# Attention experts: softmax sums moved by DMA, query and key projections as three float32r products, a new order for every engine

## The chip, the cores and the metric

One core of a Trainium2 chip. The metric is the device time of one launch of the whole kernel, in microseconds (us).

## What is computed

The kernel is a block of four sublayers on `x` of 4 batches x 512 tokens x 256 features. The change touches the second: eight experts, each a full self-attention with 16 heads of 16, weighted by a gate per token and summed.

```python
def expert_step(acc, params):
    qw, qb_, kw, kb_, vw, vb_, ow, ob_, g = params
    q = (x @ qw.T + qb_).reshape(B, S, H, Dh).transpose(0, 2, 1, 3)
    k = (x @ kw.T + kb_).reshape(B, S, H, Dh).transpose(0, 2, 1, 3)
    v = (x @ vw.T + vb_).reshape(B, S, H, Dh).transpose(0, 2, 1, 3)
    scores = jnp.einsum('bhqd,bhkd->bhqk', q, k) * scale
    p = jax.nn.softmax(scores, axis=-1)
    o = jnp.einsum('bhqk,bhkd->bhqd', p, v)
    o = o.transpose(0, 2, 1, 3).reshape(B, S, E) @ ow.T + ob_
    return (acc + o * g[..., None], None)
```

## The kernel before

`expert_stage` works on 32 *pairs* m (expert m // 4, batch m % 4). One *round* is the work between the same points of two successive pairs, and in it the steps of several pairs are interleaved. The steps of one pair, with the line of their main instruction:

- `project` (L1127): queries and keys of 128 features at a time (a = 0 to 3: two halves c, queries and keys w), float32 matmuls of 256 columns into the shared PSUM bank `SH`, 16 in a pair, cut into four *pieces* each. ScalarE then writes a float32r copy (`parts`, L1208) and a float32 copy (`raw`, L1210), and GpSimd the difference of the two (L1388). SyncE copies both by DMA (L941, `move_split`, 12 DMAs of 128 KB for each half c) into `qs` and `ks`, where a head's 48 rows are three blocks of 16: high and low parts, so that one float32r product of 48 rows has float32 accuracy.
- `maxima` (L1062, 32 steps): a *pair of heads'* scores as two float32r matmuls of 512 columns on the upper and the lower half of the array, then a row maximum on VectorE (L1256). `row_max` (L1107) transposes the maxima, ScalarE copies them (L1230), SyncE moves them (L952) into two more rows of `qs`.
- `attend` (L1074, 32 steps): the scores again, transposed and with the maximum subtracted, then an exponential on ScalarE (L1195). `maxima` and `attend` share three slots of two PSUM banks.
- `values` (L1092, 16 steps): probabilities times values, four heads at once in four column groups of the array, float32; 17 columns of weights, the 17th of ones, which gives the sum of the softmax. The weights are `vs[P, TB, HE, DH + 1]`, the result lies in the PSUM bank `OUT`. `evacuate` (L1238) copies it to `out_sb`.
- `turn_out` (L1100, 4 steps of 4 transposes) turns tokens to rows, VectorE inverts the sums (L1275) and multiplies (L1278), `turn_norm` (L1116, 2 steps of 4 transposes) turns back, ScalarE adds the bias of the values (L1244) into `onT`.
- `project_v` (L1139, 8 matmuls) makes the values, `add` (L1154, 8 matmuls) the output projection, which VectorE adds to `x` times the gate (L1289).

The order is written out by hand in `PLAN`: 64 gaps between the 32 `maxima` and 32 `attend` steps of a round, and the other steps in some of them, each with the pair that it works on ("ahead"). All engines run through the same list (`round_steps`, class `Rounds`), each taking the steps it has work in; a step's wait on an engine holds up everything behind it on that engine. SyncE has one queue: its waits (`move_split` on GpSimd, `move_max` on ScalarE, the loads of weights) hold up every later DMA. GpSimd has nothing but 128 subtractions here. `parts` has a buffer for each of the four a, `raw` two.

Of the kernel before, what the change touches and what calls it, by code (L numbers as in the profile page):

```python
# [593 lines left out]
def gelu_stage(nc, t, io, name, o, w_out):  # L594
# [104 lines left out]
PLAN = {  # L699
    0: (("values", -1, 13), ("turn_out", -1, 2),),  # L700
    1: (("values", -1, 14),),
    2: (("values", -1, 15),),
    3: (("evacuate", -1, 3),),
    4: (("project_v", 1, 0, 0),),
    5: (("project_v", 1, 0, 1),),
    7: (("project_v", 1, 0, 2), ("project_v", 1, 0, 3),),
    9: (("turn_out", -1, 3),),
    10: (("values", 0, 0),),
    11: (("turn_norm", -1, 1),),
    13: (("values", 0, 1),),  # L710
    14: (("project", 2, 0, 0),),
    15: (("project", 2, 0, 1), ("project", 2, 0, 2),),
    17: (("project", 2, 0, 3),),
    20: (("values", 0, 2), ("add", -1, 0, 0), ("add", -1, 0, 1),),
    21: (("add", -1, 0, 2),),
    22: (("add", -1, 0, 3),),
    25: (("values", 0, 3), ("evacuate", 0, 0), ("row_max", 0, 1),),
    27: (("values", 0, 4),),
    28: (("turn_out", 0, 0),),
    29: (("values", 0, 5),),  # L720
    30: (("project_v", 1, 1, 0),),
    31: (("project_v", 1, 1, 1),),
    32: (("project_v", 1, 1, 2), ("project_v", 1, 1, 3),),
    33: (("values", 0, 6),),
    34: (("add", -1, 1, 0), ("add", -1, 1, 1),),
    35: (("add", -1, 1, 2), ("add", -1, 1, 3),),
    37: (("values", 0, 7), ("evacuate", 0, 1),),
    38: (("project", 2, 1, 0), ("project", 2, 1, 1),),
    40: (("project", 2, 1, 2), ("project", 2, 1, 3),),
    43: (("values", 0, 8), ("project", 2, 2, 0),),  # L730
    44: (("project", 2, 2, 1),),
    46: (("project", 2, 2, 2),),
    47: (("project", 2, 2, 3),),
    49: (("values", 0, 9),),
    50: (("turn_out", 0, 1),),
    53: (("row_max", 1, 0),),
    54: (("values", 0, 10),),
    55: (("turn_norm", 0, 0),),
    56: (("values", 0, 11),),
    58: (("evacuate", 0, 2), ("project", 2, 3, 0), ("project", 2, 3, 1),),  # L740
    61: (("project", 2, 3, 2), ("project", 2, 3, 3),),
    62: (("values", 0, 12),),
}


def round_steps(n):

    at = {gap: [(kind, n + ahead, *arg) for kind, ahead, *arg in jobs if 0 <= n + ahead < PAIRS]  # L750
          for gap, jobs in PLAN.items()}

    def put(gap, kind, a):
        at.setdefault(gap, []).append((kind, None, a))

    if n == -2:
        for b in range(B):
            put(41, "route_hidden", b)
        put(63, "route_norm", None)
    if n == -1:  # L760
        for b in range(B):
            put(0, "route_turn", b)
        put(0, "route_logits", None)
        for i in range(PICKS):
            put(0, "route_pick", i)
        for b in range(B):
            put(4 + 2 * b, "route_gates", b)
        for j in range(T // 2):
            put(12 + 4 * j, "route_bias", j)
    steps = []  # L770
    for i in range(STEPS):
        steps += at.get(2 * i, [])
        steps += [("maxima", n + 1, i)] * (0 <= n + 1 < PAIRS)
        steps += at.get(2 * i + 1, [])
        steps += [("attend", n, i)] * (0 <= n < PAIRS)
    return steps
# [20 lines left out]
def score_tile(a):  # L797

    g, k, p = a // (2 * TB), a % (2 * TB) // 2, a % 2
    return g, k, p  # L800


def pair_slot(kind, m, a):

    if kind == "maxima" and m == 0:
# [958 lines left out]
```

## Time and profile before

| | |
|---|---|
| median of 3 runs | 2587.96 us (2587.85 to 2589.83) |
| the profiled execution | 2589.3 us, its span 2587.5 us |
| mean granted TensorE clock | 0.972 |
| busy share: PE, DVE, ACT, POOL | 95%, 65%, 60%, 9% |
| expert stage in the span | from about 175 to about 2270 us |

PE is TensorE's matmuls, PEld its weight loads, DVE VectorE, ACT ScalarE, POOL GpSimd, SP SyncE (SPq its DMA issues). A matmul's end is modelled, so on PE the time from one start to the next says more than an instruction's own time. Clock 1.00 is 2.4 GHz.

### The profile page before, as it was taken

Reading aid. Unit: us, or ns where it says so; the run is one execution under the profiler, and the core shown is the slowest. Engines: PE = TensorE matmul, PEld = TensorE weight load, DVE = VectorE, ACT = ScalarE, POOL = GpSimd, SP = SyncE. Lnnn points to the kernel's source line nnn. Section 1 sums busy time; section 2 is a strip of 40 time slices with the busy share of each in tenths; the row PEclk is TensorE's granted clock in tenths of the full one; section 3 lists DMA queues with packets and bytes.
Section 4 is the critical chain, followed back from the end, with each engine's and each line's share of the span. In section 5 each row is a group of like instructions: output and inputs, shape, how many; then the busy total and the mean of one; then the engine's idle time right before and its main releaser. Section 6 shows DMA issues by size and latency. Waiting matters only on the chain. (4 is left out here: it accounts for less than half of the span.)

```text
span 2587.5 us, 34643 instructions
## 1 busy us (share of the span) xinstructions
PE 2463.2 (95%) x13524; PEld 1201.9 (46%) x13524; DVE 1684.6 (65%) x2271; ACT 1563.6 (60%) x1962; POOL 244.6 (9%) x192
## 2 busy tenths in 40 slices
PE   6978999999999999999999999999999999867999
PEld 3765344444444444444444444444444443346788
DVE  5746766667677667666667666666676677277332
ACT  2431566666666666666666666666666666735543
POOL 2410000000000000000000000000000000003000
PEclk9986899999999999999999999999999999988999
DMA  1023444434344434344334434343443333010000
GB/s 64 1 39 48 59 58 59 55 51 64 55 58 54 66 53 60 51 63 55 51 50 63 55 51 55 59 55 51 55 59 50 51 50 51 2 50 1 1 17 17
DMA packets 71009, 123.04 MB, mean 48 GB/s; under 512 B 15160, under 2 KB 15552, under 8 KB 70464
## 3 DMA queue, kind: packets, MB, share of 16 engines
q1 hardware_dynamic: 70848, 120.83, 32.5%
q8 instruction: 108, 1.77, 0.3%
q14 instruction: 53, 0.43, 0.1%
HBM read 15.92 MB, written 2.10 MB: 7 GB/s over the span
## 5 line engine op out<-in xcount | busy, mean ns | idle before, releaser
L1256 DVE TENSOR_REDUCE experts_nmx<-ps 128x2 f32<-128x1024 f32 x1024 | 1240.2, 1223 | 532.6 <-PE ps L1062 520.7
L1195 ACT ACTIVATE experts_prob<-ps 128x1024 f32<-128x1024 f32 x1024 | 1039.6, 1027 | 538.2 <-PE ps L1074 536.2
L1092 PE MATMUL ps<-experts_prob,experts_vs 128*17 128x512 f32 x4096 | 541.2, 601 | 1.0 <-ACT experts_out_sb L1238 1.0
L1074 PE MATMUL ps<-experts_qs,experts_ks 50*128 50x512 f32 x2048 | 484.3, 470 | 18.2 <-DVE experts_nmx L1256 16.8
L1062 PE MATMUL ps<-experts_ks,experts_qs 48*128 48x512 f32 x2048 | 489.3, 475 | 3.4 <-ACT experts_prob L1195 2.2
L1074 PEld LDWEIGHTS ps<-experts_qs,experts_ks 50*128 50x128 f32 x2048 | 192.3, 185 | 361.5 <-issue 275.1
L1062 PEld LDWEIGHTS ps<-experts_ks,experts_qs 48*128 48x128 f32 x2048 | 194.5, 187 | 314.9 <-issue 273.6
L1388 POOL TENSOR_TENSOR experts_parts<-experts_raw,experts_parts 128x512 fp32r<-128x512 f32 x128 | 163.5, 1278 | 1809.1 <-ACT experts_raw L1210 1455.3
L1127 PE MATMUL ps<-main_xnT,expert_weights_wqk 128*128 128x256 f32 x1024 | 318.3, 420 | 3.8 <-ACT experts_raw L1210 2.7
L1127 PEld LDWEIGHTS ps<-main_xnT,expert_weights_wqk 128*128 128x128 f32 x1024 | 169.0, 191 | 135.0 <-issue 96.6
L1139 PE MATMUL ps<-expert_weights_wv,main_xnT 128*128 128x256 f32 x512 | 166.8, 429 | 0.0
L1154 PE MATMUL ps<-expert_weights_wo,experts_onT 128*128 128x256 f32 x512 | 151.9, 410 | 1.8 <-DVE main_x L1289 1.0
L1092 PEld LDWEIGHTS ps<-experts_prob,experts_vs 128*17 128x17 f32 x4096 | 67.9, 95 | 151.1 <-issue 142.0
L1208 ACT ACTIVATE experts_parts<-ps,expert_weights_wqk 128x512 fp32r<-128x512 f32 x128 | 88.0, 687 | 68.1 <-PE ps L1127 67.1
L1472 PE MATMUL ps<-sign_hp,main_w 128*128 128x512 f32 x512 | 123.5, 395 | 0.0
L1154 PEld LDWEIGHTS ps<-expert_weights_wo,experts_onT 128*128 128x128 f32 x512 | 84.5, 188 | 64.0 <-issue 31.6
L1139 PEld LDWEIGHTS ps<-expert_weights_wv,main_xnT 128*128 128x128 f32 x512 | 84.3, 194 | 59.8 <-issue 55.9
L1607 DVE TENSOR_TENSOR sign_hp<-main_xnT,sign_hp 128x512 fp32r<-128x512 f32 x64 | 44.3, 693 | 97.2 <-ACT sign_hp L1568 97.2
L1472 PEld LDWEIGHTS ps<-sign_hp,main_w 128*128 128x128 f32 x512 | 96.1, 188 | 21.5
L1238 ACT COPY experts_out_sb<-ps 128x512 f32<-128x512 f32 x128 | 75.0, 586 | 21.0 <-PE ps L1092 21.0
L1210 ACT ACTIVATE experts_raw<-ps,expert_weights_wqk 128x512 f32<-128x512 f32 x128 | 87.5, 683 | 0.0
L1559 ACT ACTIVATE main_xnT<-ps,main_sv 128x512 f32<-128x512 f32 x64 | 44.0, 688 | 71.3 <-PE ps L1472 71.3
(184 smaller groups left out, 1682.0 us busy)
## 6 DMA issues: line engine op xcount, KB each, us to landing
experts_qs<-experts_parts SPq DMA_DIRECT2D x384, 128.0 KB, 4.4
experts_ks<-experts_parts SPq DMA_DIRECT2D x384, 128.0 KB, 6.8
expert_weights_wqk<-in_e_qk SPq DMA_DIRECT2D x8, 514.0 KB, 3.4
experts_qs<-experts_nm SPq DMA_DIRECT2D x256, 8.0 KB
main_x<-in_x SPq DMA_DIRECT2D x4, 512.0 KB, 6.4
expert_weights_wv<-in_e_v SPq DMA_DIRECT2D x8, 256.0 KB, 7.2
expert_weights_wo<-in_e_o SPq DMA_DIRECT2D x8, 256.0 KB, 2.6
out_x<-main_x SPq DMA_DIRECT2D x4, 512.0 KB, 2.6
```

What stands on the lines that cost most here:

```text
L1062: last = nc.tensor.matmul(pair_of("maxima", m, a)[:, j, :], qs[m % 2][rows, slot, q * P:(q + 1) * P], ks[m % 2][rows, slot, :], start=True ...
L1074: last = nc.tensor.matmul(pair_of("attend", m, a)[:, j, :], ks[m % 2][rows, 2 * g + p, k * P:(k + 1) * P], qs[m % 2][rows, 2 * g + p, :], ...
L1092: last = nc.tensor.matmul(OUT[32 * j:32 * j + DH + 1, :], vs[m % 2][:, k, G4 * g + j, :], prob[:, k, j, :], start=k == 0, stop=k == TB - 1)
L1127: last = nc.tensor.matmul(SH[:, half * n:(half + 1) * n], wqk[:, col:col + P], t.xnT[:, kc, tok:tok + n], start=kc == 0, stop=kc == KC - 1)
L1139: last = nc.tensor.matmul(SH[:, tile * D:(tile + 1) * D], t.xnT[:, kc, tok:tok + P], wv[m // B % 2][:, kc * D:(kc + 1) * D], start=kc == 0 ...
L1154: last = nc.tensor.matmul(SH[:, tile * D:(tile + 1) * D], onT[:, kc, q * P:(q + 1) * P], wo[m // B % 2][:, kc * D:(kc + 1) * D], start=kc ...
L1195: nc.scalar.activation(prob[:, k, 2 * p:2 * p + 2, :], pair_of("attend", m, a), ACT.Exp, scale=DH ** -0.5)\
L1208: nc.scalar.activation(parts[:, a, 0, :], SH, ACT.Identity, bias=bias).then_inc(high_ready, 1)
L1210: nc.scalar.activation(raw[:, a % 2, :], SH, ACT.Identity, bias=bias).then_inc(raw_ready, 1)
L1256: nc.vector.tensor_reduce(nmx[:, q, :, slot], pair_of("maxima", m, a), AX.X, ALU.max, negate=True)\
L1388: nc.gpsimd.tensor_tensor(parts[:, a, 1, :], raw[:, a % 2, :], parts[:, a, 0, :].bitcast(F32), ALU.subtract)\
L1472: last = nc.tensor.matmul(target, w[:, k, c * P:(c + 1) * P], src[:, part, k, :], start=k == 0 and part == 0, stop=k == n - 1 and part == 1)
```

## The change

1. `values` uses 32 columns of weights: each of a head's 16 value columns is followed by a column of ones (`vs[..., DH, 2]`), so every second row of `OUT` is the sum.
2. `turn_out` and `turn_norm` go, with VectorE's two operations on each `turn_out` and ScalarE's on each `turn_norm`. In their place SyncE moves the rows of `out_sb` by DMA: the even rows into `nd[..., 0, :]` and one row of sums per head into `sums`, 64 x 64 (`move_out`, 2 DMAs, 4 times a pair); VectorE inverts `sums` (`invert`, twice a pair); SyncE writes it to DRAM (`keep`) and reads it back with each head's row repeated for 16 partitions (`spread`, 2 DMAs, twice a pair); GpSimd multiplies and adds the bias (`norm`). The rows of the output weights and of the bias are permuted on the host to suit.
3. `project` is three float32r products of 512 columns (high x high, high x low, low x high), two matmuls each. GpSimd splits `x` of each pair (`split_x`) and the weights of each expert (`split_w`) into high and low. ScalarE writes `raw` alone; GpSimd makes the high copy too (`project_high`, a `tensor_copy` to float32r). `parts` has two buffers instead of four.
4. `move_split` writes a head's three parts to rows three apart instead of three blocks of 16; the DMAs are as many and as large.
5. `PLAN` is one list for the whole round, without gaps, and the steps of the other engines stand in it as steps of their own; the "ahead" of SyncE's and GpSimd's steps counts along their own sequences. The rounds run from -3 to 34 instead of from -2 to 32.

```diff
 PLAN = (
+    ("add", -2, 1, 1), ("add", -2, 1, 2), ("add", -2, 1, 3), ("attend", 0, 16),
+    ("maxima", 1, 14), ("attend", 0, 17), ("project_high", 0, 0), ("added_up", -2, 1), ("values", 0, 5),
+    ("attend", 0, 18),
+    ("maxima", 1, 15), ("values", 0, 6), ("attend", 0, 19), ("move_max", 0, 0),
...
+    ("maxima", 1, 27), ("attend", 0, 30), ("attend", 0, 31), ("project", 3, 0, 0), ("project", 3, 0, 1),
+    ("project", 3, 0, 2), ("norm", -3, 0), ("values", 0, 12), ("split_w", 0, 0), ("project_taken", 3, 0),
...
+    ("maxima", 2, 9), ("move_split", 2, 0), ("project", 3, 3, 0), ("split_x", 1, 0), ("project", 3, 3, 1),
...
-ROUNDS = range(-2, PAIRS + 1)
+ROUNDS = range(-3, PAIRS + 3)
-        parts = sc.sb("parts", [P, 4, 2, S], F32R)
+        parts = sc.sb("parts", [P, 2, 2, S], F32R)
-        vs = [sc.sb(f"vs{i}", [P, TB, HE, DH + 1]) for i in range(2)]
+        vs = [sc.sb(f"vs{i}", [P, TB, HE, DH, 2]) for i in range(2)]
...
                             sp.dma_start(
-                                dst[half + g * DH:half + (g + 1) * DH, c * HC // 2:(c + 1) * HC // 2, :].bitcast(F32),
-                                parts[half:half + HALF, 2 * c + a, part, :].bitcast(F32)).then_inc(qk_moved[c], 16)
+                                dst[half + g:half + SPLIT_ROWS:3, c * HC // 2:(c + 1) * HC // 2, :].bitcast(F32),
+                                parts[half:half + HALF, a, part, :].bitcast(F32)).then_inc(qk_moved[c], 16)
...
+            def move_out(r, m, g):
+                if m >= 1 and g % 2 == 0:
+                    r.wait(normed, row_count, m - 1, g // 2)
+                r.wait(out_taken, sum_count, m, g)
+                sp.dma_start(nd[g // 2][g % 2::2, 0, :], out_sb[0::2, :]).then_inc(out_moved, 16)
+                sp.dma_start(sums[g // 2][32 * (g % 2):32 * (g % 2) + 32, :], out_sb[1::32, :]).then_inc(out_moved, 16)
...
+            def keep(r, m, c):
+                r.wait(inverse, row_count, m, c)
+                sp.dma_start(kept[c].rearrange("h (k n) -> (h k) n", n=S // 8), sums[c][:]).then_inc(inv_kept[c], 16)
+            def spread(r, m, c):
+                r.wait(inv_kept[c], lambda m: 16 * (m + 1), m)
+                for a in range(2):
+                    sp.dma_start(nd[c][a::2, 1, :], bcast(kept[c][G4 * a:G4 * (a + 1), :], 1, DH)).then_inc(inv_moved[c], 16)
...
             def project(r, m, a, i):
+                weights, x = ((wqk_high, xh), (wqk_high, xl), (wqk_low, xh))[i]
+                for kc in range(KC):
+                    col = ((w * KC + c) * KC + kc) * P
+                    last = nc.tensor.matmul(SH, weights[:, col:col + P], x[:, kc, :], start=i == 0 and kc == 0,
+                                            stop=i == 2 and kc == KC - 1)
...
+            def split_x(r, m, _):
+                if m >= 1:
+                    r.wait(misc_made, misc_count, m - 1, "project", 3)
+                x = t.xnT[:, :, (m % B) * S:(m % B + 1) * S]
+                nc.gpsimd.tensor_copy(xh[:], x).then_inc(x_high, 1)
+                r.wait(x_high, lambda m: m + 1, m)
+                nc.gpsimd.tensor_tensor(xl[:], x, xh[:].bitcast(F32), ALU.subtract).then_inc(x_split, 1)
...
+            def project_high(r, m, a):
+                r.wait(raw_ready, project_count, m, a)
+                if a == 2:
+                    r.wait(qk_moved[0], moved_count, m)
+                if a == 0 and m >= 1:
+                    r.wait(qk_moved[1], moved_count, m - 1)
+                nc.gpsimd.tensor_copy(parts[:, a % 2, 0, :], raw[:, a % 2, :]).then_inc(high_ready, 1)
...
+            def norm(r, m, c):
+                r.wait(out_moved, lambda m: 32 * sum_count(m, 2 * c + 1), m)
+                r.wait(inv_moved[c], lambda m: 32 * (m + 1), m)
+                nc.gpsimd.tensor_tensor(nd[c][:, 0, :], nd[c][:, 0, :], nd[c][:, 1, :], ALU.mult).then_inc(quotient, 1)
...
+                nc.gpsimd.tensor_scalar(onT[:, c, :], nd[c][:, 0, :], vb[:, m // B, c:c + 1], None, ALU.add).then_inc(normed, 1)
```

Of the steps of one round on PE, counted off the two lists: before, 64 pairs of score matmuls, 16 `values`, 8 steps of transposes and 32 float32 matmuls of 256 columns (12 alone, 10 times two in a row); a score pair had a step of another kind ahead of it or behind it 84 times. After: 64 pairs, 16 `values`, 2 steps of transposes, 16 float32 matmuls in 4 runs of four, 24 float32r matmuls of 512 columns in 6 runs; 52 times a step of another kind stands next to a score pair.

## Rows read from the trace of the kernel before

**Rows 1.** The page, busy us (share of the span) and instructions
```profile
PE 2463.2 (95%) x13524; PEld 1201.9 (46%) x13524; DVE 1684.6 (65%) x2271; ACT 1563.6 (60%) x1962; POOL 244.6 (9%) x192
```

**Rows 2.** Busy us by stretch: us, PE, PEld, DVE, ACT, POOL, PEclk, DMA share, GB/s
```profile
400.00:462.75 62.75, 62.44 (x353) 26.18 (x353) 43.55 (x48) 42.20 (x51) 5.11 (x4) 1.00 0.40 52
```

**Rows 3.** Waits from 500 to 2000 us: total us, times, longest us
```profile
DVE experts_nmx L1256 <- PE ps L1062: 395.4, 406, 1.7
...
PEld ps L1074 <- DVE experts_nmx L1256: 49.0, 96, 0.9
```

**Rows 4.** Timeline of PE inside one round: start us, us, instruction, count
```profile
1002.47 0.70 PE L1127 MATMUL ps<-main_xnT,expert_weights_wqk 128*128 128x256 f32 x2
1003.09 0.50 PE L1074 MATMUL ps<-experts_qs,experts_ks 50*128 50x512 f32 x2
...
1007.17 1.05 PE L1092 MATMUL ps<-experts_prob,experts_vs 128*17 128x512 f32 x8
1008.15 0.49 PE L1074 MATMUL ps<-experts_qs,experts_ks 50*128 50x512 f32 x2
1008.58 0.66 PE L1100 MATMUL ps<-main_const,experts_out_sb 128*128 128x128 f32 x4
1009.16 0.50 PE L1062 MATMUL ps<-experts_ks,experts_qs 48*128 48x512 f32 x2
1009.50 0.40 PE L1074 MATMUL ps<-experts_qs,experts_ks 50*128 50x512 f32 x2
...
1015.69 1.13 PE L1127 MATMUL ps<-main_xnT,expert_weights_wqk 128*128 128x256 f32 x4
1016.75 0.51 PE L1062 MATMUL ps<-experts_ks,experts_qs 48*128 48x512 f32 x2
```

**Rows 5.** Timeline of PE in the last stage, float32r products on 128 rows
```profile
2443.10 3.83 PE L1472 MATMUL ps<-sign_hp,main_w 128*128 128x512 f32 x16
2446.77 1.09 PE L1472 MATMUL ps<-sign_xp,main_w 128*128 128x512 f32 x4
```

**Rows 6.** The page, weight loads of the sums and the projections
```profile
L1127 PEld LDWEIGHTS ps<-main_xnT,expert_weights_wqk 128*128 128x128 f32 x1024 | 169.0, 191 | 135.0 <-issue 96.6
...
L1092 PEld LDWEIGHTS ps<-experts_prob,experts_vs 128*17 128x17 f32 x4096 | 67.9, 95 | 151.1 <-issue 142.0
```

**Rows 7.** Groups from 500 to 2100 us: ACT and DVE work removed
```profile
L1208 ACT ACTIVATE experts_parts<-ps,expert_weights_wqk 128x512 fp32r<-128x512 f32 x102 | 70.1, 687 | 23.6 <-PE ps L1127 22.8
...
L1278 DVE TENSOR_TENSOR experts_on<-ps,experts_rinv 128x256 f32<-128x256 f32 x103 | 43.7, 425 | 3.6
```

**Rows 8.** The page, the one arithmetic group on POOL in this stage
```profile
L1388 POOL TENSOR_TENSOR experts_parts<-experts_raw,experts_parts 128x512 fp32r<-128x512 f32 x128 | 163.5, 1278 | 1809.1 <-ACT experts_raw L1210 1455.3
```

**Rows 9.** Timeline of the DMA queue of SP: issue of one transfer of split rows
```profile
1003.33 3.85 SPq L941 DMA_DIRECT2D experts_qs<-experts_parts  x6
1007.21 3.90 SPq L941 DMA_DIRECT2D experts_ks<-experts_parts  x6
1011.49 2.90 SPq L952 DMA_DIRECT2D experts_qs<-experts_nm  x4
```

**Rows 10.** Busy us while that transfer drains, columns as in rows 2
```profile
1004.00:1016.00 12.00, 11.68 (x71) 4.72 (x70) 8.29 (x9) 9.14 (x12) 1.28 (x1) 1.00 0.99 129
```

**Rows 11.** The page, DMA issues: KB each, median us to landing
```profile
out_x<-main_x SPq DMA_DIRECT2D x4, 512.0 KB, 2.6
```

**Rows 12.** Timeline, start of the stage
```profile
174.75 6.96 POOL L1392 MEMSET experts_ks<- 128x4096 f32 x2 [44.25 <-POOLq L260]
...
174.79 1.97 PE L1127 MATMUL ps<-main_xnT,expert_weights_wqk 128*128 128x256 f32 x8 [1.07 <-PEq L260]
```

**Rows 13.** Timeline of PE, the first attend step
```profile
269.88 0.50 PE L1074 MATMUL ps<-experts_qs,experts_ks 50*128 50x512 f32 x2 [0.89 <-DVE experts_nmx L1256]
```

**Rows 14.** Timeline, the first attend step of the last pair
```profile
2218.60 0.49 PE L1074 MATMUL ps<-experts_qs,experts_ks 50*128 50x512 f32 x2
```

**Rows 15.** Timeline, end of the stage
```profile
2258.59 0.59 ACT L1238 COPY experts_out_sb<-ps 128x512 f32<-128x512 f32 x1 [2.35 <-PE ps L1092]
...
2262.34 1.97 PE L1154 MATMUL ps<-expert_weights_wo,experts_onT 128*128 128x256 f32 x8 [0.87 <-ACT experts_onT L1244]
```

More of the change, by code:

```diff
@@ L696 @@
 PICKS = 6
[L699 to L743, printed above, removed]
@@ L746, in round_steps @@
-def round_steps(n):
[L750 to L769, printed above, removed]
-    steps = []
[L771 to L775, printed above, removed]
-    return steps
@@ new lines @@
+ROUTE_BEFORE = {("project", 0, 2, 0): [("route_hidden", None, b) for b in range(B)],
+                ("maxima", 0, 0): [("route_norm", None, None)] + [("route_turn", None, b) for b in range(B)]
+                + [("route_logits", None, None)] + [("route_pick", None, i) for i in range(PICKS)]}
+for b in range(B):
+    ROUTE_BEFORE["maxima", 0, 2 + b] = [("route_gates", None, b)]
+for j in range(T // 2):
+    ROUTE_BEFORE["maxima", 0, 6 + 2 * j] = [("route_bias", None, j)]
+def round_steps(n):
+    steps = []
+    for kind, ahead, *arg in PLAN:
+        step = (kind, n + ahead, *arg)
+        if 0 <= n + ahead < PAIRS:
+            steps += ROUTE_BEFORE.get(step, []) + [step]
+    return steps
@@ L800, in score_tile @@
     return g, k, p
+SLOT_LIST = [s for n in ROUNDS for s in round_steps(n) if s[0] in ("maxima", "attend")]
+SLOTS = {s: s[2] % 2 if s[:2] == ("maxima", 0) else i % 3 for i, s in enumerate(SLOT_LIST)}
+SLOT_BEFORE, SLOT_LAST = {}, {}
+for s in SLOT_LIST:
+    SLOT_BEFORE[s] = SLOT_LAST.get(SLOTS[s])
+    SLOT_LAST[SLOTS[s]] = s
+ROUTE_OVER = next(s for s in SLOT_LIST if SLOTS[s] == 2)
 def pair_slot(kind, m, a):
-    if kind == "maxima" and m == 0:
-        return a % 2
-    return (2 * STEPS * (m - (kind == "maxima")) + 2 * a + (kind == "attend")) % 3
+    return SLOTS[kind, m, a]
 def slot_before(kind, m, a):
-    i = 2 * STEPS * (m - (kind == "maxima")) + 2 * a + (kind == "attend")
-    for j in range(i - 1, i - 2 * STEPS, -1):
-        n, at = divmod(j, 2 * STEPS)
-        before = ("attend", n, at // 2) if at % 2 else ("maxima", n + 1, at // 2)
-        if 0 <= before[1] < PAIRS and pair_slot(*before) == pair_slot(kind, m, a):
-            return before
-    return None
+    return SLOT_BEFORE[kind, m, a]
 class Rounds:
@@ L978, in _ @@
             for out, src in r_loads:
                 sp.dma_start(out, src).then_inc(r_loaded, 16)
-            Rounds(sp, {"row_max": move_max, "project": project, "project_v": project_v, "add": add})
+            Rounds(sp, {"move_max": move_max, "move_split": move_split, "move_out": move_out, "load_qk": load_qk,
+                        "keep": keep, "spread": spread})
         @block.tensor
@@ L1046, in pair_free @@
                 before = slot_before(kind, m, a)
-                if kind == "maxima" and m == 1 and a == 1:
+                if (kind, m, a) == ROUTE_OVER:
                     pe.wait_ge(r_bias, T // 2)
@@ L1391, in _ @@
             for i in range(2):
                 nc.gpsimd.memset(ks[i][:].bitcast(F32), 1.0).then_inc(k_ones, 1)
-            Rounds(pool, {"project": project})
+            split_weights(0)
+            Rounds(pool, {"split_x": split_x, "split_w": split_w, "project_high": project_high, "split_low": split_low, "norm": norm})
 EARLY = 2
```

248 lines of the change are left out of this document (131 added, 117 removed).

## The prediction

> **What bounds the kernel now.** First the page: PE is busy 2463 of 2587 us, DVE, ACT and POOL far less [rows 1]. Then a stretch of one round in the expert stage: of 62.75 us PE is busy 62.44 at the full clock of 2.4 GHz, DVE 43.55, ACT 42.20, POOL 5.11, DMA 0.40 [rows 2]. Then who waits: from 500 to 2000 us DVE waits 395 us for PE, the weight loads of `attend` only 49 us for DVE [rows 3]. So the stage is a queue of PE steps without holes; what leaves PE shortens it, what leaves DVE or ACT does not. From the first attend step of the first pair, 269.88, to that of the last, 2218.60 [rows 13, 14], lie 31 rounds of 62.86 us. The other stages are not touched.
>
> The PE timeline gives each step's price as the time to the next start [rows 4]. A score pair between two steps of another kind costs 0.43 (1008.15 to 1008.58), with one such neighbour 0.34 (1009.16 to 1009.50): a change of kind costs the pair 0.09. A `values` step costs 0.98 (1007.17 to 1008.15), a step of four transposes 0.58. A float32 matmul (two records) costs 0.62 alone between pairs (1002.47 to 1003.09), two in a row 1.06; four in a row take 1.97, of which some 0.07 are the modelled end: 1.9 [rows 15].
>
> **The change on PE, per round.**
> Transposes: six steps of 0.58 go [rows 4], -3.5.
> Float32 matmuls: before, 12 alone (7.4) and 10 doubles (10.6), 18.0; after, four runs of four, 7.6 [rows 4, 15]: -10.4. This holds the old query and key projections and the better company of the others.
> The new products: 16 float32r matmuls of 512 columns on 128 rows take 3.67 us from start to start, 0.23 each [rows 5]; 24 of them 5.5, and 12 ends of runs at 0.09 make 1.1: +6.6. The upper end is the 0.43 of a lone score pair for each, 10.3 in place of 5.5; I take 0.23, the same operation, shape and type.
> Score pairs: their changes of kind go from 84 to 52, 32 times 0.09: -2.9.
> `values` with 32 columns: a load of 17 columns takes 95 ns, one of 128 takes 191 [rows 6], so 15 more columns are 13 ns. One exposed load a step gives 0.2 us a round, all eight 1.7; the four column groups already stream side by side (eight records in 0.98 us), so +0.2.
> Sum: 62.75 - 3.5 - 10.4 + 6.6 - 2.9 + 0.2 = 52.75 us.
>
> **What lies beside it.** DVE loses four multiplies of 0.43 a round [rows 7] and four smaller inversions, and gains two inversions of 64 x 64: about 41 us. ACT loses four copies of 0.69 [rows 7] and two like them: about 38. Both fit under 52.75, but stand at 78% and 72% where they stood at 69% and 67%. Their results free the three slots of PE's score pairs, so some of the waits that were 0.3 us a round (62.75 - 62.44) grow. The nearest bound below is that 0.3; above, ten pairs a round each held up for 0.3, 3 us. I take 1.1 more: **53.85 us a round**.
>
> POOL: a two-operand operation of 512 elements takes 1.28 us [rows 8], a memset 0.86 ns per element (6.96 us for 2 x 4096) [rows 12]. A copy to float32r is between, 0.44 to 1.28 for 512. Per round: four copies, four subtractions, `split_x` (1024 elements copied and subtracted) and two `norm` (two operations each) make 14 to 20 us besides waits, up from 5. None of it is on PE's path unless it comes late: `project` of a pair waits for `split_x`, and ACT's `project_taken` for the subtraction two before; behind a late `project_taken` ACT's exponentials queue up. The splitting of the weights comes once in four rounds, 3.4 to 5.1 us, between the last projection of one pair and the first of the next, which lie half a round, some 27 us, apart in the list.
>
> SP: an issue takes 0.64 us (3.85 for six) [rows 9]. Before there are 32 a round; added are 8 in `move_out`, 2 in `keep`, 4 in `spread`: 46, or 29 us of 54. A `move_split` drains at a DMA share of 0.99, 129 GB/s [rows 10]: 1.57 MB, 12.2 us, so it lands about 13 us after its first issue. Rows three apart can leave that as it is, or, if the sixteen neighbouring rows are what slows it, bring it down to the issue's 7.7 us and a landing, 2.6 as for the output [rows 11]: 10.3. I take the middle. What `move_out`, `keep` and `spread` move is 1.1 MB a round, 8.5 us at 129 GB/s beside today's 0.40 of 62.75: a share of 0.63. Their latency is covered by the 0.7 of a round, 37 us, that the list leaves between a pair's last `evacuate` and its `add`; `evacuate` itself waits until the one before has left `out_sb`, and they stand at least 7 of 32 `maxima` apart, 12 us.
>
> **The ends of the stage.** POOL's first 7 us are the memsets [rows 12]; behind them now come the splits of weights and of `x`, 6.9 to 10.2 us. The first projection, at 174.79 [rows 12], moves back by 14 to 17: +15, in which PE has nothing to do. At the other end, from the last `evacuate` (2258.59) to the first `add` (2262.34) took 3.75 us [rows 15]; now it is copy 0.6, two issues 1.3, landing 2.6, inversion 0.25, `keep` 0.6 + 2.6, `spread` 1.3 + 2.6, `norm` 2.2, about 14 to 15: +11 (+7 if landings are half as long, +19 if twice).
>
> **Sum.** 31 x (62.86 - 53.85) = 279, less 26: 253 us. Against the profiled execution's 2589.3: 2336. The median of the runs is 1.3 us below that execution, so 2335. With waits from 0 to 2.5 us a round this case runs from 2305 to 2385.
>
> **The rivals.**
> *The chain through SP and POOL binds.* `parts` now has two buffers, so in each round these follow each other: `move_split` of one half, POOL's copy, `split_x` and three operations more, SP's `move_max` and a `move_out` (6 issues), `move_split` of the other half, POOL's next four operations, and on SP two `keep` with their landing and two `spread` (2 x 3.2 + 2 x 1.3). At the lower prices 10.3 + 6.9 + 3.9 + 10.3 + 3.4 + 9 = 44 us, at the upper ones 13.2 + 10.2 + 3.9 + 13.2 + 5.1 + 9 = 55. With 3 us of waits for ACT inside it, 57.6 a round: 2335 + 31 x 3.75 = 2451. For it: it lies that near. Against: it takes all the upper prices. Chance 0.18.
> *Slower: the same chain without overlap.* If all of SP's and POOL's work in a round ran one after the other, two `move_split` (26.4), POOL at 1.28 per 512 (20.5), the 22 other issues (14.1) and two landings of `keep` (5.2) make 66.2 us; it decides from 62.9 on. 31 x 3.3 + 26 = 128: 2716. Against it: SP and POOL work for different pairs most of the time. Chance 0.05.
> *Four of sixteen DMA engines carry `spread`.* At 129 GB/s on sixteen engines [rows 10], 128 KB on four takes 4.1 us in place of 1.0; the four of a round are 12 us later, which on the middle of the chain above (49) makes 61.6 a round: 2575. Nothing in the trace shows a transfer with four rows outermost, so the chance is small, 0.03. The Trainium skill (DMA: Bandwidth & Descriptors, Rules for kernel authors) speaks against this step: a DMA whose outermost dimension has fewer than 16 entries, such as a repeat, is confined to that many engines, and `spread` reads four heads' rows. By that rule the time would be this rival's if nothing overlapped, and the forecast's if those 37 us hold it.
> *The three products don't run at one pass*: 24 x 0.43 adds 4.8 a round, 2484. The last stage says otherwise [rows 5]. Chance 0.04.
> *Better than forecast*: no new waits and split rows that land at the issue's pace, 52 us a round: 2278. Chance 0.10.
> The forecast keeps 0.60.
>
> **How the numbers follow.** The range takes in the forecast and the first rival up to its middle, 2285 to 2460; outside remain the slower case 0.05, the late `spread` 0.03, the slow products 0.04, about 0.05 of the first rival's upper part and 0.03 of the better case. Faster by over 0.2% (5 us, about what a measurement of this kernel can tell): 0.60 + 0.18 + 0.04 + 0.10, and 0.01 of the late `spread`: 0.93. Its other 0.02 is within; slower 0.05.
>
> **What would show it.** Right: PE busy over 95% of a round of 53 to 55 us, no L1100 and L1116 left, the product lines at about 0.23 us a matmul, lone score pairs at 0.43, POOL at 14 to 20 us a round, the first projection near 190. Wrong: PE's weight loads waiting long for ACT's exponentials, with ACT in turn waiting for POOL's subtraction (the first rival); SP never idle (the second); `spread` landing later than `move_out` by over 3 us (the third); product matmuls of 0.4 us. A round under 52.5 or over 60 would say that the sum of PE's steps was wrong or does not bind.

## The result, and the profile of the changed kernel

The changed kernel takes **2320.9 us** (median of four runs, 2317.9 to 2325.4) against 2588.35 for the kernel before on the same chip: a ratio of 0.8967, 95% interval 0.895 to 0.8985. The forecast was 2335, the range 2285 to 2460. The execution profiled below took 2317.88 us, 3.0 below the median, with a span of 2316.1.

The page first: busy time of each engine (beside [rows 1]), the DMA queue that carries all of the kernel's own transfers, and the split moves' issues with KB each and median us to landing.

```profile
PE 2148.5 (93%) x12500; PEld 1105.7 (48%) x12500; DVE 1626.4 (70%) x2078; ACT 1436.3 (62%) x1770; POOL 634.0 (27%) x528
...
q1 hardware_dynamic: 99520, 156.50, 20.3%
...
experts_qs<-experts_parts SPq DMA_DIRECT2D x384, 128.0 KB, 2.8
experts_ks<-experts_parts SPq DMA_DIRECT2D x384, 128.0 KB, 2.8
```

Then busy us by engine in two rounds (columns as in [rows 2]).

```profile
455.00:507.60 52.60, 52.16 (x322) 23.13 (x320) 41.29 (x42) 38.26 (x44) 16.45 (x14) 1.00 0.24 84
1000.00:1052.60 52.60, 51.91 (x316) 22.93 (x316) 42.60 (x42) 37.39 (x44) 19.83 (x16) 1.00 0.37 102
```

PE still fills the round: 52.16 of 52.60, where it was 62.44 of 62.75. VectorE's 41.3 and ScalarE's 38.3 fit beneath it, now at 79% and 73%; GpSimd's 5.1 became 16.5 to 19.8; the full clock is granted in both. The waits of ScalarE for GpSimd and of PE's matmuls, from 500 to 1900 us (in all, times, longest), are short: nothing else has taken over.

```profile
ACT experts_raw L1196 <- POOL experts_parts L1384: 12.0, 26, 0.5
PE ps L1080 <- DVE experts_nmx L1231: 10.6, 28, 0.8
```

Last the PE timeline inside a round, to be laid beside [rows 4].

```profile
1001.36 1.06 PE L1096 MATMUL ps<-experts_prob,experts_vs 128*32 128x512 f32 x8
1002.36 0.50 PE L1080 MATMUL ps<-experts_qs,experts_ks 50*128 50x512 f32 x2
...
1003.02 0.74 PE L1119 MATMUL ps<-experts_xh,expert_weights_wqk_high 128*128 128x512 f32 x2
1003.60 0.63 PE L1119 MATMUL ps<-experts_xl,expert_weights_wqk_high 128*128 128x512 f32 x2
1004.15 0.50 PE L1068 MATMUL ps<-experts_ks,experts_qs 48*128 48x512 f32 x2
...
1007.38 1.99 PE L1146 MATMUL ps<-expert_weights_wo,experts_onT 128*128 128x256 f32 x8
1009.31 0.50 PE L1080 MATMUL ps<-experts_qs,experts_ks 50*128 50x512 f32 x2
```

`values` takes 1.00 from start to start (1001.36 to 1002.36); four product matmuls 1.13 (1003.02 to 1004.15); four float32 matmuls in a run 1.93 (1007.38 to 1009.31).

Where the 271.4 us between the two spans (2587.5 and 2316.1) went: from the first attend step of the first pair to that of the last lie 1639.4 us, 31 rounds of 52.88, against 1948.7 before [rows 13, 14]: 309.3 saved. The first attend step comes at 290.3 instead of 269.9, 20.4 lost; from the last pair's first attend step to the end it takes 386.4 instead of 368.9, 17.5 lost. The forecast had 279 saved and 26 lost, so two errors partly made up for each other: the rounds came out 30 us better and the ends 12 us worse.

```profile
290.31 0.40 PE L1080 MATMUL ps<-experts_qs,experts_ks 50*128 50x512 f32 x2
...
1929.74 0.40 PE L1080 MATMUL ps<-experts_qs,experts_ks 50*128 50x512 f32 x2
```

### The profile page after: what moved, and what is told of

It is laid out like the page before. It is cut to its first block and busy times, and to the rows that moved or that the text cites. A ratio compares the mean times of both kernels' runs of the same rounds, so it can differ in the third digit from the quotient of the medians.

```text
span 2316.1 us, 33056 instructions
## 1 busy us (share of the span) xinstructions
PE 2148.5 (93%) x12500; PEld 1105.7 (48%) x12500; DVE 1626.4 (70%) x2078; ACT 1436.3 (62%) x1770; POOL 634.0 (27%) x528
## 3 DMA queue, kind: packets, MB, share of 16 engines
q1 hardware_dynamic: 99520, 156.50, 20.3%
## 5 line engine op out<-in xcount | busy, mean ns | idle before, releaser
L1096 PE MATMUL ps<-experts_prob,experts_vs 128*32 128x512 f32 x4096 | 549.2, 609 | 4.3 <-ACT experts_out_sb L1220 3.7
L1080 PE MATMUL ps<-experts_qs,experts_ks 50*128 50x512 f32 x2048 | 443.4, 445 | 23.3 <-DVE experts_nmx L1231 17.7
L1068 PE MATMUL ps<-experts_ks,experts_qs 48*128 48x512 f32 x2048 | 453.8, 445 | 7.8 <-DVE experts_nmx L1231 5.3
L1377 POOL CAST experts_parts<-experts_raw 128x512 fp32r<-128x512 f32 x128 | 78.4, 612 | 605.8 <-DMA experts_ks<-experts_parts 552.6
L1096 PEld LDWEIGHTS ps<-experts_prob,experts_vs 128*32 128x32 f32 x4096 | 81.4, 108 | 179.7 <-issue 155.1
L1146 PE MATMUL ps<-expert_weights_wo,experts_onT 128*128 128x256 f32 x512 | 129.2, 396 | 16.1 <-POOL experts_onT L1399 15.2
L1131 PE MATMUL ps<-expert_weights_wv,main_xnT 128*128 128x256 f32 x512 | 130.8, 399 | 0.0
L1119 PE MATMUL ps<-experts_xh,expert_weights_wqk_high 128*128 128x512 f32 x256 | 97.4, 463 | 23.1 <-POOL experts_xl L1356 20.5
L1399 POOL TENSOR_SCALAR experts_onT<-experts_nd,expert_weights_vb 128x512 f32<-128x512 f32 x64 | 100.3, 1566 | 66.0 <-PE ps L1146 62.4
L1392 POOL TENSOR_TENSOR experts_nd<-experts_nd 128x512 f32<-128x512 f32 x64 | 82.0, 1281 | 84.8 <-DMA experts_nd<-kept 82.2
```

Of the source, the lines that this page charges most:

```text
L1068: last = nc.tensor.matmul(pair_of("maxima", m, a)[:, j, :], qs[m % 2][rows, slot, q * P:(q + 1) * P], ks[m % 2][rows, slot, :], start=True ...
L1080: last = nc.tensor.matmul(pair_of("attend", m, a)[:, j, :], ks[m % 2][rows, 2 * g + p, k * P:(k + 1) * P], qs[m % 2][rows, 2 * g + p, :], ...
L1096: last = nc.tensor.matmul(OUT[32 * j:32 * (j + 1), :], vs[m % 2][:, k, G4 * g + j, :, :].rearrange("p d a -> p (d a)"), prob[:, k, j, :], ...
L1119: last = nc.tensor.matmul(SH, weights[:, col:col + P], x[:, kc, :], start=i == 0 and kc == 0, stop=i == 2 and kc == KC - 1)
L1131: last = nc.tensor.matmul(SH[:, tile * D:(tile + 1) * D], t.xnT[:, kc, tok:tok + P], wv[m // B % 2][:, kc * D:(kc + 1) * D], start=kc == 0 ...
L1146: last = nc.tensor.matmul(SH[:, tile * D:(tile + 1) * D], onT[:, kc, q * P:(q + 1) * P], wo[m // B % 2][:, kc * D:(kc + 1) * D], start=kc ...
```

## Experiments

Two theories stood to be told apart. **Mine**: a round is the sum of PE's steps, the gain comes from fewer of them and from company of their own kind, and transfers and GpSimd are cover. **The rival**: the serial chain through SyncE's transfers and GpSimd sets the round, or nearly. Figures per round are the distance between first attend steps of successive pairs; rounds at a change of expert are 0.4 to 1.3 us longer in the changed kernel.

### Grouping alone, in the kernel before

Only the list of steps of the kernel before is changed: the four matmuls of each projection, value projection and sum stand where one of them stood.

```diff
-    4: (("project_v", 1, 0, 0),),
-    5: (("project_v", 1, 0, 1),),
-    7: (("project_v", 1, 0, 2), ("project_v", 1, 0, 3),),
+    7: (('project_v', 1, 0, 0), ('project_v', 1, 0, 1), ('project_v', 1, 0, 2), ('project_v', 1, 0, 3)),
```

> The kernel before with only its order changed: the four float32 matmuls of each projection, value projection and sum stand together (22 places a round become 8); transposes, transfers, queues and splitting as before. Theory (14 places fewer, each worth a lone float32 matmul's 0.15 to 0.2 us and a change of kind of 0.09, both ways): 14 x 0.3 to 0.39 = 4.2 to 5.4 us a round, 31 rounds, 130 to 167 us less than 2588: 2420 to 2460. Rival (four in a run hold the pairs up for 1.7 us, and VectorE and ScalarE, at 44 and 42 of 62.75 us, then come late): less than half of it, 2520 to 2590.

Measured: 2569.3 us (ratio 0.9927, 0.9912 to 0.9941), 62.04 us a round: a fifth of what the theory asked. The rival of this run held. A round of it in busy us, and the largest wait of its matmuls from 500 to 1900 us:

```profile
1015.50:1077.50 62.00, 58.70 (x358) 27.18 (x354) 43.22 (x49) 42.02 (x50) 5.12 (x4) 1.00 0.39 52
...
PE ps L1063 <- DVE experts_nmx L1245: 46.3, 69, 0.9
```

PE's work did fall, from 62.4 [rows 2] to 58.7; but 3.3 us of holes opened, where 0.3 had been. Runs of 1.9 us leave score pairs bunched between them, and three score buffers are not enough for a bunch:

```profile
1016.87 0.50 PE L1051 MATMUL ps<-experts_ks,experts_qs 48*128 48x512 f32 x2
1017.21 0.40 PE L1063 MATMUL ps<-experts_qs,experts_ks 50*128 50x512 f32 x2
1017.45 0.40 PE L1051 MATMUL ps<-experts_ks,experts_qs 48*128 48x512 f32 x2
1018.70 0.50 PE L1063 MATMUL ps<-experts_qs,experts_ks 50*128 50x512 f32 x2 [0.85 <-DVE experts_nmx L1245]
```

Three pairs are issued within 0.58 us, each takes VectorE or ScalarE over a microsecond to read, and the fourth stands 0.85.

### The same grouping, placed with care

As the last kernel, with the runs, `values` and transposes moved by up to seven places, so that long steps and pairs alternate; nothing is added or removed.

```diff
-    7: (('project_v', 1, 0, 0), ('project_v', 1, 0, 1), ('project_v', 1, 0, 2), ('project_v', 1, 0, 3)),
-    9: (('turn_out', -1, 3),),
-    10: (('values', 0, 0),),
+    8: (('project_v', 1, 0, 0), ('project_v', 1, 0, 1), ('project_v', 1, 0, 2), ('project_v', 1, 0, 3)),
...
```

> The kernel before with the four float32 matmuls of each projection and sum together, as in the run with 62.04 us a round, but with the 8 runs, the 16 value steps and the transposes moved by up to seven places so that no more than three or four pairs stand between two of them. Same steps, same number, same changes of kind. Theory (grouping is worth 4.2 to 5.4 us a round, and the waits for the three score buffers ate it where the runs stood where chance put them): rounds of 57 to 59 us, 2410 to 2470. Rival (with ScalarE's two evacuations of each projection and the turned-back sums, this kernel's VectorE and ScalarE can't follow closer pairs, however the steps stand): 61 to 62 us a round, 2540 to 2575.

Measured: **2390.7 us** (0.9236, 0.9224 to 0.9249), 56.2 us a round, better than the theory's own figure. The rival is out.

```profile
1004.60:1060.80 56.20, 56.19 (x354) 27.33 (x354) 42.79 (x49) 41.45 (x50) 5.12 (x5) 1.00 0.49 67
```

The holes are gone (56.19 of 56.20), with 42.8 us of work on VectorE and 41.5 on ScalarE, nearly as before. But the changes of kind are not the same, as the text above has it: counted off the trace, a step of another kind stands next to a score pair 48 times a round here, 60 times in the list above and 84 in the kernel before, since the moves also brought long steps next to each other. Of the 5.8 us a round between the two grouped lists 3.3 are the holes, and 12 changes at 0.09 make about 1.1; the other 1.4 are not accounted for. The theory priced only the 14 places that grouping removes, so its figure could be beaten.

So **198 us were to be had by order alone**, with every transpose, transfer and float32 projection still in place. Measured by this list, 6.6 of the 10.2 us by which an ordinary round got shorter (62.8 to 52.6) are to be had from order, and 3.6 from what the changed kernel computes and moves otherwise. It is one list against another: the changed kernel's own has 52 changes of kind.

### Two ways to spoil the changed kernel's order

First, the sixteen float32 matmuls that are left are taken apart again, one at a time between pairs.

```diff
-    ("project_v", 1, 0, 2), ("project_v", 1, 0, 3),
...
+    ('project_v', 1, 0, 1),
+    ('attend', 0, 21),
+    ('project_v', 1, 0, 2),
+    ('values_taken', 1, 0),
+    ('maxima', 1, 18),
+    ('project_v', 1, 0, 3),
```

> The changed kernel with the sixteen float32 matmuls of the value projections and of the sums of the attend outputs taken apart again: each stands alone between two pairs of the other kind where it was one of four in a run. The number of instructions and their sizes don't change. Theory (a lone float32 matmul takes 0.62 where it takes 0.43 to 0.48 in a run, and each place costs the pair behind it a change of kind of 0.09): 16 x 0.14 + 24 x 0.09 = 4.5 us a round more, about +140 us, 2440 to 2480. Rival (order is cover, the round is set by how many columns TensorE has): 2321 to 2340. Second rival (the runs of four starve VectorE and ScalarE, so taking them apart gives back some of it): less than half, +30 to +70.

Measured: 2478.5 us, +158, and 57.9 us a round instead of 52.6: the theory's price in full and a little more (+5.3 against 4.5; some 0.4 of it is a wait of the lone matmuls for VectorE, 10.7 us in 24 waits). Both rivals are out: where the pairs have time, a lone float32 matmul costs what [rows 4] said.

Second, the pairs of the attend pass and of the maxima pass are put into strict alternation, in the same places.

```diff
-    ("maxima", 1, 27), ("attend", 0, 30), ("attend", 0, 31), ("project", 3, 0, 0), ("project", 3, 0, 1),
+    ('attend', 0, 30),
+    ('maxima', 1, 28),
+    ('attend', 0, 31),
```

> The changed kernel with its pairs of score matmuls in strict alternation (one of the attend pass, one of the maxima pass, and so on), in the same places of the order; all other steps keep their places, and the number of steps is the same. Theory (the order written by hand is what lets runs of four stand together without a wait: VectorE frees a score buffer in 1.22 us, ScalarE in 1.03, and there are three buffers): waits for both return, 2 to 4.5 us a round, 2380 to 2460. Rival (only the number of steps and changes of kind counts): within 10 us of 2321.

Measured: 2428.7 us, +108, rounds of 55.6 to 57.2. The waits came, but not only those expected. Its largest one on PE, from 500 to 1900 us, and where it arises:

```profile
PE ps L1258 <- ACT experts_raw L1308: 48.3, 24, 2.0
...
1000.15 0.69 ACT L1308 ACTIVATE experts_raw<-ps,expert_weights_wqk 128x512 f32<-128x512 f32 x1 [2.71 <-POOL experts_parts L1496]
...
1000.89 2.48 PE L1258 MATMUL ps<-expert_weights_wo,experts_onT 128*128 128x256 f32 x8 [2.01 <-ACT experts_raw L1308]
```

About once a round (24 times in 1400 us) a sum waits 2.0 us for ScalarE, which waits for GpSimd's subtraction. That the subtraction itself is late because the attend steps it waits for come later in this list is argued, not shown. With short waits for score buffers PE's holes make 2.8 us a round, 0.44 in the changed kernel. The rest of the loss is not waiting. In about half of the rounds the granted clock is 0.97, and these are 1.3 us longer than those at 1.00 with the same holes; in stretches of equal length, 53.2 us of busy PE hold 314 matmuls in one case and 324 in the other:

```profile
500.00:556.00 56.00, 53.23 (x314) 23.81 (x312) 40.48 (x42) 37.80 (x44) 16.28 (x15) 0.97 0.23 78
1084.00:1140.00 56.00, 53.22 (x324) 23.81 (x322) 41.49 (x43) 38.42 (x45) 16.35 (x14) 1.00 0.23 78
```

### What the removed and the new steps are worth

The three products replaced by float32 matmuls in the same places; GpSimd goes on splitting x and the weights, though TensorE no longer reads them.

```diff
-                weights, x = ((wqk_high, xh), (wqk_high, xl), (wqk_low, xh))[i]
...
+                for j in ((0, 1), (2,), (3,))[i]:
+                    half, kc = divmod(j, 2)
...
+                    last = nc.tensor.matmul(SH[:, half * n:(half + 1) * n], wqk[:, col:col + P], t.xnT[:, kc, tok:tok + n],
+                                            start=kc == 0, stop=kc == KC - 1)
```

> The changed kernel with the projections of queries and keys as float32 matmuls again, in the same places of the order (16 of 256 columns a round instead of 48 of 256 columns in float32r, and each place one change of kind as now); GpSimd still splits x and the weights, which TensorE then doesn't read. Theory (three float32r products cost nearly what float32 in a run costs; the gain came from running together, and from the transposes and pairs): 16 x 0.43 us and the ends of the runs, 8.1 us a round against 6.77, so 1.3 us a round more, +41 us over 31 rounds, 2355 to 2370. Rival (the three products are what made the kernel faster): 3 us a round or more, 2415 and up. Second rival (TensorE's steps are partly hidden): no change, 2321.

Measured: 2348.9 us, +28, rounds of 53.7: +1.1 where the theory had 1.3, and 6 us below its range. The three products are worth a tenth of the gain.

Then the transposes of the row maxima done four times over, 24 more in places where transposes stand anyway.

```diff
-                for q in range(TB):
+                for q in [q for _ in range(4) for q in range(TB)]:
```

> The changed kernel with the four transposes of each row-maximum step done four times over (24 transposes a round more, in the two places where eight stand now, so no change of kind is added). It prices what the removed transposes of the attend outputs were worth in the round. Theory (every step of TensorE is on the path that sets the round): 24 x 0.109 us = 2.6 us a round, +81 us, 2395 to 2410. Rival (transposes run beside VectorE's and ScalarE's work on the three score buffers, so part of it is hidden): less than half, 2325 to 2360.

Measured: 2380.9 us, +60, rounds of 54.45: +1.9 of the 2.6 added. Neither side exactly: 70% is paid. Here PE shows no idle time at all:

```profile
402.90:457.40 54.50, 54.50 (x348) 25.26 (x344) 41.30 (x44) 38.40 (x45) 16.41 (x14) 1.00 0.23 80
```

The added steps filled the round's 0.44 us of holes, and only the rest made it longer; where the last 0.3 of the difference went wasn't followed up.

### The split rows in blocks again

The changed kernel with the fourth part undone, so that a DMA writes 16 neighbouring rows.

```diff
-                                dst[half + g:half + SPLIT_ROWS:3, c * HC // 2:(c + 1) * HC // 2, :].bitcast(F32),
+                                dst[half + g * DH:half + (g + 1) * DH, c * HC // 2:(c + 1) * HC // 2, :].bitcast(F32),
```

> The changed kernel with the split rows written in blocks of 16 neighbouring rows again; all else stays. Theory (TensorE's steps fill the round and the moves' transfers are cover only): the landing of a split move goes back from 2.8 us to somewhere between the 4.4 and 6.8 us that the kernel before showed and the 13 us of the forecast, the round stays at 52.6 to 53.2 us, and only the ramp, which waits for two such moves in a row, grows by 3 to 12 us: 2321 to 2335. Rival (the chain from SyncE over the transfers to GpSimd and back sets the round once its transfers are slow): some 10 us more in a chain that is run twice a round, rounds of 55 us or more, 2385 and up.

Measured: 2390.6 us (four runs from 2384 to 2398), **+70**; rounds mostly between 53.3 and 60.2, 55.3 on average. My theory fell here and the rival held. On the page the same bytes now hold the engines twice as long, 41.0% against 20.3:

```profile
q1 hardware_dynamic: 99520, 156.50, 41.0%
...
experts_qs<-experts_parts SPq DMA_DIRECT2D x384, 128.0 KB, 4.5
experts_ks<-experts_parts SPq DMA_DIRECT2D x384, 128.0 KB, 6.8
```

One of the long rounds (680.8 to 740.9) shows the whole chain, in the timelines of SyncE's queue, GpSimd, ScalarE and PE:

```profile
680.22 3.81 SPq L936 DMA_DIRECT2D experts_qs<-experts_parts  x6
684.07 3.83 SPq L936 DMA_DIRECT2D experts_ks<-experts_parts  x6
...
695.51 0.61 POOL L1377 CAST experts_parts<-experts_raw 128x512 fp32r<-128x512 f32 x1 [15.31 <-DMA experts_ks<-experts_parts]
...
697.57 0.69 ACT L1196 ACTIVATE experts_raw<-ps,expert_weights_wqk 128x512 f32<-128x512 f32 x1 [2.09 <-POOL experts_parts L1384]
698.15 2.99 ACT L1187 ACTIVATE experts_prob<-ps 128x1024 f32<-128x1024 f32 x3
...
699.22 0.80 PE L1080 MATMUL ps<-experts_qs,experts_ks 50*128 50x512 f32 x2 [1.77 <-ACT experts_prob L1187]
```

The move is issued at 680.22; GpSimd's copy, which needs `parts` free, starts 15.3 us later; ScalarE waits 2.09 for the subtraction that follows it, with three exponentials behind; PE waits 1.77. In this round the wait is the smaller part of the damage, as busy us in that stretch show:

```profile
688.00:694.00 6.00, 6.00 (x40) 2.29 (x38) 4.16 (x7) 4.88 (x6) 0.00 (x0) 1.00 1.09 126
694.00:700.00 6.00, 4.23 (x29) 1.39 (x28) 4.08 (x4) 3.91 (x5) 2.44 (x3) 0.92 0.21 54
700.00:706.00 6.00, 6.00 (x25) 2.34 (x24) 2.76 (x3) 3.35 (x5) 0.00 (x0) 0.50 0.04 10
706.00:712.00 6.00, 6.00 (x20) 2.19 (x18) 3.19 (x3) 2.44 (x4) 2.50 (x2) 0.50 0.14 45
```

Behind the hole the granted clock stands at 0.50, 1.2 GHz, from 700 to 712: PE does 45 matmuls there where 12 us hold some 75 at 2.4 GHz. Over all 31 rounds the 2.4 us lost in each are about half holes (2.0 us a round against 0.8, the first and last rounds included); most of the rest lies in the rounds with a lower clock. In the changed kernel the same two steps are 10.0 us apart (issued at 643.74, copied at 653.71) to 10.6 (612.75, 623.31), and there ScalarE finds the subtraction done.

### The rows three apart alone

The other direction: that one line in the kernel before.

```diff
-                                dst[half + g * DH:half + (g + 1) * DH, c * HC // 2:(c + 1) * HC // 2, :].bitcast(F32),
+                                dst[half + g:half + SPLIT_ROWS:3, c * HC // 2:(c + 1) * HC // 2, :].bitcast(F32),
```

> The kernel before with one part of the change alone: the split rows written three apart instead of in blocks of 16. Theory (the layout shortens the transfers, but in the kernel before the chain through them has time to spare, since GpSimd works 5.1 us of a round and no wait of TensorE ends with a transfer): landings of the split moves fall from 4.4 and 6.8 us to 2.5 to 3 us, the DMA share of q1 falls from 32.5% to under 20%, and the time stays within 0.2% of 2588, but for 3 to 6 us in the ramp: 2580 to 2592. Rival (transfers in blocks delay the kernel before as they delay the changed one): 20 us or more less, under 2568.

Measured: 2588.1 us, ratio 1.0002 (0.9993 to 1.0011): nothing. The transfer changed as it does in the changed kernel, with landings of 2.8 us for both; this is the stretch of [rows 10] again, and the queue's line of the page (32.5% before):

```profile
1004.00:1016.00 12.00, 11.68 (x72) 4.80 (x68) 8.80 (x9) 9.13 (x12) 1.28 (x1) 1.00 0.40 135
...
q1 hardware_dynamic: 70848, 120.83, 13.7%
```

So the edit is worth 0 us by itself and 70 us under the rest of the change. It isn't a gain of its own. That it pays for the two buffers of `parts` and for GpSimd's longer list is read from the waits above; no run gave `parts` its four buffers back.

### The start, and a kernel faster than both

The memsets of the key tiles go from GpSimd to VectorE.

```diff
+                nc.vector.memset(ks[i][:].bitcast(F32), 1.0).then_inc(k_ones, 1)
...
-                nc.gpsimd.memset(ks[i][:].bitcast(F32), 1.0).then_inc(k_ones, 1)
```

> The changed kernel with the two memsets of the key tiles on VectorE instead of GpSimd, so that GpSimd's splitting of the weights and of x, for which the first projection waits, starts at once. Theory (the start is a chain through GpSimd, and the memset of 7 us stands first in it): first projection at about 181 us instead of 187.7, and 4 to 7 us less in all, 2314 to 2317. Rival (the first maxima wait for the routing steps and for the projections of the next pair, not for the first projection): no change, 2319 to 2323.

Measured: 2313.0 us (2310.9 to 2323.0), 8 less: the theory held, by a little more than its range. The first projection comes at 182.24 instead of 187.66.

In addition the routing steps stand before the second pair's projections.

```diff
-                ("maxima", 0, 0): [("route_norm", None, None)] + [("route_turn", None, b) for b in range(B)]
+                ("project", 1, 0, 0): [("route_norm", None, None)] + [("route_turn", None, b) for b in range(B)]
```

> As the run with the memsets on VectorE, and in addition the routing steps, which stood before the first maxima, stand before the projections of the second pair, so that the engine turns the routing's hidden layer while GpSimd still splits the second pair's x. Theory (the first maxima, at 232.9 us, come late because the routing stands behind an idle time of 5.6 us that GpSimd's splitting sets): first maxima 9 to 16 us earlier than in the changed kernel, 2304 to 2312. Rival (routing on VectorE and ScalarE sets the first maxima, wherever its TensorE part stands): the same as with the memsets alone.

Measured: 2312.3 us, the same as without it: the rival held. The first maxima stand at 227.32, with the memsets alone at 227.54: moved ahead, PE's part of the routing waits for VectorE instead.

```profile
209.02 1.09 PE L1020 MATMUL ps<-main_const,experts_prob 128*128 128x128 f32 x4 [7.33 <-DVE experts_prob L1289]
```

Last, that kernel with its list rearranged once more, by up to a few places.

```diff
-    ("maxima", 1, 20), ("values", 0, 8), ("project_high", 0, 1), ("move_split", 1, 1), ("attend", 0, 24),
+    ('project_high', 0, 1),
+    ('row_max', 1, 0),
+    ('values', 0, 8),
+    ('attend', 0, 24),
```

> As the run with the memsets on VectorE and the routing earlier, with the order of the round rearranged once more: the same steps, places moved by a few, two changes of kind fewer a round and a few steps brought next to each other where three score buffers still cover it. Theory (waits are near 0.1 us a round already, so only the changes of kind are left to gain): 0.2 to 0.7 us a round, 2290 to 2307. Rival (the order has no slack: any move brings waits of VectorE or of the chain through GpSimd): 2312 to 2340.

Measured: **2301.3 us** (0.8893, 0.888 to 0.8907), 20 less than the changed kernel; 52.1 us a round, 0.5 less. The time lies in the theory's range, but its reason is the smaller part. Waits were not near 0.1 us a round; PE's holes were 0.44 and are now 0.12, so 0.32 of the 0.5 us are waits, and two changes of kind at 0.09 make the rest:

```profile
455.00:507.00 52.00, 51.88 (x322) 23.38 (x320) 41.27 (x42) 37.98 (x45) 16.38 (x14) 1.00 0.25 84
```

## Why the prediction was right, point by point

**The sum of PE's steps: right.** Forecast 52.75 us, and rounds of 52.6 away from the changes of expert. Counted from 400 to 1900 us as times to the next start, per round: score pairs 21.05 where they were 23.99, the 2.9 forecast; products 6.8 against 6.6; float32 runs 7.7 against 7.6; transposes 1.4, 3.6 less. `values` at 0.996 against 0.983 each gives the 0.2.

**The waits: mis-sized.** The text took 1.1 us a round more than the 0.3 of before; PE's holes are 0.44 in an ordinary round (52.60 less 52.16) and 0.61 on average from 500 to 1900 us, where they were 0.33. With the longer rounds at the changes of expert and at the start the average is 52.88, 1.0 below the 53.85 forecast: 30 us over 31 rounds, some 0.8 of the 1.0 from this term. The bounds, 0.3 and ten pairs held up by 0.3, were right, and the choice between them not. It was a choice about the list: holes of 3.3 us in the list grouped by chance and 2.8 in strict alternation show that the upper bound was no fantasy. The range beside it was added up with a slip: by the text's own terms waits of 0 to 2.5 us give 2301 to 2378, not 2305 to 2385. Nothing hangs on it.

**Order was left out as a cause.** The text gave grouping a price per step and took it for granted that the list would deliver it. The four float32 matmuls of each projection and sum put together gave 20 us in one list and 198 in another.

**The split moves: the step that failed.** "I take the middle" of 10.3 to 13 us from first issue to landing; by GpSimd's copy, which waits for it, it is 10.0 to 10.6, the lower end. It looked harmless, since both ends were called cover. It wasn't: at 15.3, with rows in blocks, the round loses 2.4 us and the time is 2391. So the first rival, priced at 57.6 a round and 2451, is a true mechanism with the signs the text gave it (ScalarE behind GpSimd's subtraction), kept off only by the layout of the rows; with two prices open from 10.3 to 13.2 and a sum that reached 55, a chance of 0.18 was low. It was priced at rounds of 57.6, with 3 us of waits inside the chain; they came at 55.3, mostly from 53.3 to 60.2, since only some rounds are hit hard, and about half of the 2.4 us over the changed kernel is not waiting but mostly the lower clock behind the holes, which the text did not price.

**GpSimd: right.** 14 to 20 us a round were forecast, 16.5 to 19.8 measured. A copy of 512 takes 0.61 (between 0.44 and 1.28); the two operations of `norm` take 2.85 together (1.28 and 1.57) instead of 2.2.

**The start: only half seen.** The first projection moved back by 12.9 (forecast 14 to 17), yet the first attend step by 20.4. "In which PE has nothing to do" ended the thought at the first projection. What is late next is the second pair's projection, which stands ahead of the first maxima in the new list, behind GpSimd, which waits for the first pair's move before it may split:

```profile
187.66 1.22 PE L1119 MATMUL ps<-experts_xh,expert_weights_wqk_high 128*128 128x512 f32 x2 [14.86 <-POOL experts_xl L1356]
...
211.26 1.19 PE L1119 MATMUL ps<-experts_xh,expert_weights_wqk_high 128*128 128x512 f32 x2 [5.64 <-POOL experts_xl L1356]
...
207.10 0.61 POOL L1377 CAST experts_parts<-experts_raw 128x512 fp32r<-128x512 f32 x1 [10.06 <-DMA experts_ks<-experts_parts]
207.65 1.04 POOL L1354 CAST experts_xh<-main_xnT 128x1024 fp32r<-128x1024 f32 x1
208.78 2.34 POOL L1356 TENSOR_TENSOR experts_xl<-main_xnT,experts_xh 128x1024 fp32r<-128x1024 f32 x1
```

In the first pairs nothing covers the chain, so there it binds as the rival says.

**The end: nearly right.** From the last `evacuate` to the first `add` it takes 17.0 us against 3.75, so +13.3 for a forecast +11:

```profile
1973.37 0.59 ACT L1220 COPY experts_out_sb<-ps 128x512 f32<-128x512 f32 x1 [1.19 <-PE ps L1096]
...
1990.39 3.62 PE L1146 MATMUL ps<-expert_weights_wo,experts_onT 128*128 128x256 f32 x8 [15.17 <-POOL experts_onT L1399]
```

Not forecast: after 15 idle us those sums run at the lower clock, 3.62 instead of 1.99; and 3.6 us are lost before that `evacuate` already, which comes 43.6 us after the last pair's first attend step where it came 40.0 after it. The cause of those 3.6 stays open.

**Four DMA engines: true and harmless.** In the last pair's tail, where `spread` has the engines nearly to itself, the DMA share is 0.22, near four of sixteen:

```profile
1977.50:1980.50 3.00, 0.00 (x0) 0.00 (x0) 1.79 (x9) 0.00 (x0) 0.00 (x0) 0.93 0.22 73
```

The Trainium skill (DMA: Bandwidth & Descriptors, Rules for kernel authors) confines a DMA whose outermost dimension is smaller than 16 to that many engines; the trace agrees, with 0.22. The 37 us of cover hold it in the round, and it costs some microseconds at the end only. **The slower rivals** are out: SyncE idles for several microseconds between its batches, and a product matmul takes 0.28 in company (1.13 for four, ends included), not 0.43. The better case, rounds of 52 us and 2278, was not reached: its rounds were missed by 0.6 to 0.9.

## What to carry to other kernels

Grouping steps of one kind pays their price per step only if the order leaves the buffers time: count the pairs that stand between two long steps against the number of buffers and the time in which each is read, and move steps before adding any. Price the serial chain of a round with the transfer times of both layouts; cover that is nearly used up turns an edit worth nothing into one worth 70 us. At the start and the end of a pipeline ask again, for every term called cover, what covers it there.

## What the runs showed that was not expected

A DMA that writes sixteen neighbouring rows was compared with one that writes sixteen rows three apart, with the same bytes and the same number of DMAs. In the kernel before the first takes 0.99 of the engines' time at 129 GB/s, the second 0.40 at 135. In the changed kernel the first drains at 126 to 134 GB/s with a share over 1.0, and the second as fast as it is issued:

```profile
1035.50:1042.00 6.50, 6.50 (x44) 2.75 (x40) 4.81 (x4) 3.71 (x5) 0.00 (x0) 1.00 0.56 194
```

The Trainium skill (SBUF — State Buffer, Door 1: The DMA port swizzle) says why this can be: four neighbouring partitions share a port, so 16 neighbours reach four ports, and by its formula rows three apart over 48 reach eight; it gives 104 GB/s for four and 189 for eight. The trace agrees with the factor of two in the engines' time (41.0% and 20.3%), but not with the 104: 126 to 134 GB/s were measured for sixteen neighbouring rows, with several DMAs in flight. Which ports were used no run shows.

The hole of 1.77 us in PE's work in the round with rows in blocks was followed by 12 us at half the clock. In the kernel before with its steps grouped by chance, holes of 0.85 us were not: its round has the clock at 1.00. In strict alternation one hole of 2.0 us a round was followed by the lower clock in about half of the rounds and not in the others.
